# The agent attention and the router logits of an adaptive-norm block, formed from x itself on TensorE

### What is the reference?

```python
x = L0_attn_x                                        # (4, 1024, 256) float32
mod = (silu(L0_c) @ L0_wmod).reshape(4, 6, 1, 256)   # sa, ca, ga, sb, cb, gb: one row of 256 per batch
h = layernorm(x) * (1 + ca) + sa
q, k, v = split(h @ w_qkv.T)                         # 256 columns each
agent = q @ w_conv1                                  # one number per token
agent_attn = softmax((agent * 256**-0.5) @ k)        # (4, 256)
score = softmax(agent_attn @ v.T)                    # (4, 1024)
agent_v = score @ v                                  # (4, 256)
x = x + ga * softmax(agent[:, :, None], axis=-1) * agent_v[:, None, :]
h = layernorm(x) * (1 + cb) + sb
logits = h.reshape(4096, 256) @ Wr.T                 # 48 experts
vals, idx = top_k(logits.T, 128)                     # 128 tokens for each expert
...                                                  # experts on h[idx], then a second block (linear attention, network)
```

### What does the change do?

`setup` and `agent_attention` become one function, `front`, without loops. The modulated rows h of the first attention are no longer formed. x is transposed on TensorE (64 blocks of 128 by 128, copied to SBUF by ScalarE); the dot products of a row are a float32 matmul of that tile with one column; the weighted sums are a float32 matmul of an x tile with one column of coefficients, 128 channels at a time. Mean, reciprocal deviation, gain and shift are applied on small tiles (one number per token, or one column per batch). x comes in four DMAs, one for each batch, ahead of the second modulation weights; the zeroing of the two sums in HBM moves from the logits stage into `front`. The update of x moves from the end of the attention into the logits stage, where ScalarE normalises the rows, TensorE transposes them, ScalarE modulates them in transposed form (as they leave PSUM), TensorE transposes them back and ScalarE copies the rows for the store to HBM; VectorE keeps the update, the statistics and the copy of the logits, and GpSimd only the reciprocal square root.

```diff
-def agent_attention(nc, mk, g):
...
-                    rows = h[:, bass.ds(b * TB, TB), :]
-                    dve.wait_ge(rows_ready, b + 1)
-                    v(dve.tensor_tensor(prod[:], rows, probe[:].unsqueeze(1).to_broadcast([P, TB, D]), ALU.mult))
-                    v(dve.tensor_reduce(agent[:, bass.ds(b * TB, TB)], prod[:], AX.X, ALU.add))
-                    v(dve.tensor_tensor(masked[:, 0], agent[:, bass.ds(b * TB, TB)].unsqueeze(2).to_broadcast([P, TB, B]),
-                                        g.eye_b[:, bass.ds(b, 1), :].to_broadcast([P, TB, B]), ALU.mult))
-                    dve.wait_ge(mix_done, b + 1)
-                    dve.tensor_scalar(masked[:, 1], masked[:, 0], float(D) ** -0.5, None, ALU.mult).then_inc(masked_ready, 1)
...
-                with pool.Fori(0, B) as b:
-                    pool.wait_ge(var_ready, b + 1)
-                    rsqrt_rows(pool, rstd, var, g.minus_half, TB, rstd_ready)
-                    rows = h[:, bass.ds(b * TB, TB), :]
-                    pool.wait_ge(normalised, b + 1)
-                    pool.tensor_tensor(rows, rows, mod[:, bass.ds(b, 1), CA, :].to_broadcast([P, TB, D]), ALU.mult).then_inc(scaled, 1)
-                    pool.wait_ge(scaled, b + 1)
-                    pool.tensor_tensor(rows, rows, mod[:, bass.ds(b, 1), SA, :].to_broadcast([P, TB, D]), ALU.add).then_inc(rows_ready, 1)
...
-                with pe.Fori(0, B) as b:
-                    pe.wait_ge(masked_ready, b + 1)
-                    for j in range(TB):
-                        last = pe.matmul(mix_ps[0:B, bass.ds(b, 1), :], masked[:, 1, j, :], h[:, bass.ds(b * TB + j, 1), :],
-                                         start=(j == 0), stop=(j == TB - 1))
-                    last.then_inc(mix_done, 1)
...
+def front(nc, mk, g, a):
...
+                source = a["L0_attn_x"].rearrange("b (t p) d -> b p t d", p=P)
+                for b in range(B):
+                    sp.dma_start(g.x[:, b * TB:(b + 1) * TB, :], source[b]).then_inc(x_in[b], 16)
...
+                sp.wait_ge(zeroed, 3)
+                for part in g.expert_sums:
+                    for i in range(4):
+                        sp.dma_start(part.rearrange("(i p r) d -> i p (r d)", i=4, p=P)[i], zero[:]).then_inc(zero_out, 16)
...
+                for u in range(KD * NG):
+                    n, k = u // KD, u % KD
+                    act.wait_ge(x_turned, u + 1)
+                    act.activation(xT[:, k, n * GT:(n + 1) * GT], ring[:, u % 4, :], ACT.Copy).then_inc(xT_ready, 1)
...
+                def statistics(b):
+                    tiles = slice(b * TB, (b + 1) * TB)
+                    dve.wait_ge(x_in[b], 16)
+                    layer_norm_stats(v, g.spare, st, mv[:, tiles], var[:, tiles], TB, lambda j: g.x[:, b * TB + j, :], LN_EPS, var_ready)
...
+                def token_dots(products, done):
+                    v(dve.tensor_tensor(by_batch(moved[:]), by_batch(mv[:, :, 0]), per_tile(sums[:, 0:B]), ALU.mult))
+                    dve.wait_ge(done, 1)
+                    v(dve.tensor_tensor(moved[:], products, moved[:], ALU.subtract))
+                    v(dve.tensor_tensor(moved[:], moved[:], rstd[:], ALU.mult))
...
+                for b in range(B):
+                    statistics(b)
...
+                dve.wait_ge(rstd_ready, B)
+                token_dots(DOT, dots_done)
+                v(dve.tensor_tensor(by_batch(pair[:, 1, :]), by_batch(moved[:]), per_tile(sums[:, B:2 * B]), ALU.add))
+                v(dve.tensor_tensor(coef[:], pair[:, 1, :], rstd[:], ALU.mult))
+                dve.sem_inc(coef_ready, 1)
+                v(dve.tensor_tensor(pair[:, 0, :], coef[:], mv[:, :, 0], ALU.mult))
+                dve.sem_inc(pair_ready, 1)
...
+                v(dve.tensor_reduce(totals[:], ALL.rearrange("p (s j) -> p s j", j=TB), AX.X, ALU.add))
+                v(dve.scalar_tensor_tensor(offset[:], shift, float(D) ** -0.5, per_half(totals[:, B:2 * B]), ALU.mult, ALU.mult))
+                dve.wait_ge(mix_done, 1)
+                v(dve.tensor_tensor(mixT[:], halves(MIX), per_half(totals[:, 0:B]), ALU.subtract))
+                v(dve.tensor_tensor(mixT[:], mixT[:], gain, ALU.mult))
+                v(dve.scalar_tensor_tensor(mixT[:], mixT[:], float(D) ** -0.5, offset[:], ALU.mult, ALU.add))
+                dve.sem_inc(mixT_ready, 1)
...
+                def turn_x(n):
+                    pe.wait_ge(x_in[n // 2], 16)
+                    for k in range(KD):
+                        u = KD * n + k
+                        if u >= 4:
+                            pe.wait_ge(xT_ready, u - 3)
+                        for j in range(G):
+                            last = pe.transpose(ring[:, u % 4, j * P:(j + 1) * P], g.x[:, n * G + j, k * P:(k + 1) * P], g.ident[:])
+                        last.then_inc(x_turned, 1)
+                def dots(out, n):
+                    for i in range(n * G, (n + 1) * G):
+                        for k in range(KD):
+                            last = pe.matmul(out[:, i:i + 1], xT[:, k, i * P:(i + 1) * P], probe[:, k, i // TB:i // TB + 1],
+                                             start=(k == 0), stop=(k == KD - 1))
+                    return last
+                def sum_of(out, parts):
+                    for i, part in enumerate(parts):
+                        last = pe.matmul(out, g.ones[:], part, start=(i == 0), stop=(i == len(parts) - 1))
+                    return last
+                def mix(out):
+                    for b in range(B):
+                        for k in range(KD):
+                            for j in range(b * TB, (b + 1) * TB):
+                                last = pe.matmul(out[:, k * B + b:k * B + b + 1], g.x[:, j, k * P:(k + 1) * P], coef[:, j:j + 1],
+                                                 start=(j == b * TB), stop=(j == (b + 1) * TB - 1))
+                    return last
...
+                def mod_rows(l, n):
+                    for k in range(KD):
+                        last = pe.matmul(ring[0:B, n, :], cT[:, l, k, :], wmod[:, l, k, n * 512:(n + 1) * 512],
+                                         start=(k == 0), stop=(k == KD - 1))
+                    if n == 2:
+                        last.then_inc(rows_done, 1)
...
+                for i, s in enumerate((SA, CA, SB, CB)):
+                    for c in range(KD):
+                        for k in range(KD):
+                            at = (i * KD + c) * B
+                            last = pe.matmul(MOD_T[:, at:at + B], wmod[:, 0, k, s * D + c * P:s * D + (c + 1) * P], cT[:, 0, k, :],
+                                             start=(k == 0), stop=(k == KD - 1))
+                last.then_inc(modT_done, 1)
+                turn_x(0)
+                turn_x(1)
+                pe.wait_ge(probed, 1)
+                sum_of(SUM, [probe[:, k, :] for k in range(KD)]).then_inc(sum_done, 1)
+                for n in range(NG):
+                    if n + 2 < NG:
+                        turn_x(n + 2)
+                    pe.wait_ge(xT_ready, KD * (n + 1))
+                    last = dots(DOT, n)
+                last.then_inc(dots_done, 1)
+                for n in range(3):
+                    mod_rows(0, n)
+                pe.wait_ge(pair_ready, 1)
+                sum_of(ALL, [pair[:].rearrange("p i n -> p (i n)")]).then_inc(all_done, 1)
+                pe.wait_ge(coef_ready, 1)
+                mix(MIX).then_inc(mix_done, 1)
+                pe.wait_ge(mixT_ready, 1)
...
+                pe.wait_ge(value_probed, 1)
+                sum_of(SUM2, [probe[:, k, :] for k in range(KD)]).then_inc(sum2_done, 1)
+                for n in range(NG):
+                    last = dots(DOT2, n)
+                last.then_inc(dots2_done, 1)
...
+                pe.wait_ge(peak_ready, 1)
+                pe.transpose(PEAK_T, peak[:], g.ident[:]).then_inc(peak_turned, 1)
+                pe.wait_ge(diag_ready, 1)
+                pe.matmul(PEAKS, g.ones[0:B, :], peak_diag[:], start=True, stop=True).then_inc(peaks_done, 1)
+                mod_rows(1, 2)
+                pe.wait_ge(pair2_ready, 1)
+                sum_of(ALL2, [pair[:].rearrange("p i n -> p (i n)")]).then_inc(all2_done, 1)
+                pe.wait_ge(coef2_ready, 1)
+                mix(MIX2).then_inc(mix2_done, 1)
+                pe.wait_ge(spread_ready, 1)
                 for b in range(B):
                     for k in range(KD):
+                        last = pe.matmul(wide[:, b, :], mixT_b[:, k, b, :], wT[:, 1, k, :], start=(k == 0), stop=(k == KD - 1))
...
+                        def update(n):
+                            for j in range(n * G, (n + 1) * G):
+                                row = g.x[:, j, :]
+                                v.mark(dve.scalar_tensor_tensor(row, g.gated[:, n // 2, :], g.tok[:, j:j + 1], row, ALU.mult, ALU.add))
+                            v.sync()
...
+                        for n in range(NG):
+                            if n + 1 < NG:
```

(201 more changed lines are left out.)

444 lines of the change are left out of this document (144 added, 300 removed).

### Where does the old version spend its time?

How to read it: one execution, slowest core, us unless ns; L and a number is a source line. 1 busy time by engine, 2 the same in 40 slices (tenths; PEclk the granted TensorE clock), 3 DMA queues, 4 the chain that set the end, 5 groups by cost and what they waited for, 6 DMA issues and landing times. The chain is left out here.

```text
span 1869.7 us, 21255 instructions
## 1 busy us (share of the span) xinstructions
PE 1510.4 (81%) x7738; PEld 1225.4 (66%) x7738; DVE 1199.7 (64%) x1856; ACT 541.2 (29%) x765; POOL 352.8 (19%) x362
## 2 busy tenths in 40 slices
PE   3235253059999956999999699999994999999998
PEld 1012113059999955666665588888883888888887
DVE  4753669932222227887873787878772666688885
ACT  0000021013333312322222233333331555455552
POOL 0720230035555520123112500000000000000000
PEclk8567676579999978999999899999995999999999
DMA  6000539029999832111111200001005000000001
GB/s 242 0 0 0 216 117 336 0 69 296 294 296 296 239 87 66 34 34 34 34 56 45 94 0 23 23 23 35 23 12 139 23 23 23 1 1 23 12 23 35
DMA packets 124573, 155.56 MB, mean 83 GB/s; under 512 B 13776, under 2 KB 93384, under 8 KB 123344
## 3 DMA queue, kind: packets, MB, share of 16 engines
q1 hardware_dynamic: 103120, 127.74, 21.1%
q0 software_dynamic: 9216, 12.59, 3.3%
q10 hardware_dynamic: 12160, 14.21, 2.2%
HBM read 120.90 MB, written 33.60 MB: 83 GB/s over the span
## 5 line engine op out<-in xcount | busy, mean ns | idle before, releaser
L2128 PE MATMUL ff_down<-ff_w,ff_hid 128*128 128x256 f32 x1024 | 238.0, 379 | 0.0
L2128 PEld LDWEIGHTS ff_down<-ff_w,ff_hid 128*128 128x128 f32 x1024 | 193.0, 190 | 28.4
L932 PE MATMUL h_ps<-xT,w 128*128 128x128 f32 x1536 | 193.0, 285 | 1.0 <-ACT xT L873 1.0
L932 PEld LDWEIGHTS h_ps<-xT,w 128*128 128x128 f32 x1536 | 186.4, 198 | 1.6 <-issue 0.9
L903 DVE TENSOR_TENSOR pre<-h_ps,b1T 128x1024 f32<-128x1024 f32 x48 | 58.8, 1224 | 178.6 <-PE h_ps L932 178.6
L124 POOL TENSOR_TENSOR ff_rstd<-ff_var,minus_half 128x4 f32<-128x4 f32 x24 | 24.2, 1009 | 705.7 <-DVE ff_var L119 522.2
L967 PE MATMUL k_ring<-w_hi,hT_hi 128*128 128x512 f32 x256 | 118.0, 461 | 9.3 <-DVE hT_lo L1127 6.4
L1308 PE MATMUL k_acc<-wide_rows,hk 128*128 128x512 f32 x256 | 120.9, 604 | 4.2 <-ACT wide_rows L1252 4.2
L2112 PE MATMUL ff_ring<-ff_rowsT_hi,ff_w_hi 128*128 128x512 f32 x256 | 120.8, 472 | 0.0
L967 PE MATMUL q_ring<-w_hi,hT_hi 128*128 128x512 f32 x256 | 109.4, 427 | 8.8 <-PEq L107 6.8
L1597 PE MATMUL q_out_ps<-kv_sums,wide_rows 128*128 128x256 f32 x512 | 115.5, 379 | 0.0
(11 more groups left out here) (325 smaller groups left out, 2977.0 us busy)
## 6 DMA issues: line engine op xcount, KB each, us to landing
w<-in_L_ffn_W_dram SPq DMA_DIRECT2D x48, 1024.0 KB, 5.9
w<-in_L_ffn_W_dram SPq DMA_DIRECT2D x48, 256.0 KB, 6.0
expert_sum_dram<-zero ACTq DMA_DIRECT2D x8, 1024.0 KB, 10.2
b_rows<-in_L_ffn_b_dram SPq DMA_DIRECT2D x48, 128.0 KB, 8.6
x<-in_L_attn_x_dram SPq DMA_DIRECT2D x1, 4096.0 KB, 23.6
h_dram<-hg SPq DMA_DIRECT2D x8, 512.0 KB, 2.9
hk<-expert_sum_dram SPq DMA_DIRECT2D x8, 512.0 KB, 4.5
hT_hi<-expert_sum_dram SPq DMA_DIRECT2D x8, 512.0 KB, 5.3
```

The lines of the kernel that those rows point to most:

```text
L932: last = pe.matmul(h_ps[:, q % 2, s * KD + c, :], w1[:, q, s, k, c::KD], xT[:, q % 2, k, :], start=(k == 0), stop=(k == KD - 1))
L2128: last = pe.matmul(down[:, j // 2, j % 2, :], hid[:, n % 2, c, j * P:(j + 1) * P], w2[n // NG][:, c, :], start=(c == 0), stop=(c == CF - 1))
```

### What were the times without the change?

| | |
|---|---|
| median of 3 runs | 1876.22 us (1874.54 to 1878.06) |
| the profiled execution: its time, its span | 1871.84 us, 1869.7 us |
| mean granted clock of TensorE | 0.896 |
| busy: TensorE, its weight loads, VectorE, ScalarE, GpSimd | 81%, 66%, 64%, 29%, 19% |

### Faster or slower?

Run time went down by 2.8%.

The changed kernel takes 1822.57 us, the median of four runs (1821.07 to 1823.53), against 1875.78 us (1874.54 to 1878.06) for the kernel before: a ratio of 0.9721 with a 95% interval of 0.9705 to 0.9737, 53.2 us less. The profiled execution took 1821.07 us, its span is 1819.3 us, its mean granted clock 0.905.

What follows compares the result with a forecast made beforehand. The work ahead of the selection's first MAX8 was taken to set the gain: front 133 us instead of 187, logits stage 68, MAX8 near 203 instead of 270.3, 67 us gained. Predicted 1811 us, 8 in 10 between 1792 and 1854.

Steps and rivals of the forecast that it cites:

- what the selection's first MAX8 gains, the end gains too: Token selection: nothing behind its first MAX8 is touched, so its earlier start, 203 instead of 270.3 us, shortens the total by 67.
- the price of the one-column phases: Front: each phase of 128 load and matmul pairs, 126 ns a pair, takes 18 us, its start at the lower clock.
- the forecast end of the front: Attention without the update of x: the sum of its terms ends at 133 us instead of 187.
- the smaller terms around them: Front: modulation columns until 17 us, modulation rows from 46 until 52, softmax and probe 9, peaks 7, values and gating 12.
- The lower clock: TensorE at the lower clock in the one-column phases alone: some 1855 us, held quite possible, a third or more.
- The way to a slower kernel: TensorE at 1.2 GHz: phase 31 us, front end near 195, logits stage 81, time 1882 us; slower given 0.05.
- The logits stage: From the front's end to the MAX8: 8 groups of 7 us, 9 ahead, 3 behind, 68 us with the update of 12.8.
- A group: Logits stage: transpose 1.1 to 2, modulate 1.3, transpose back 1.1 to 2, logits 2.75, hand-overs 0.4, about 7 us.
- The chain itself: Logits stage: one group is a chain of transpose, modulate, transpose back, logits and hand-overs, about 7 us.
- the logits term: Logits stage: the logits of one group take 2.75 us (22.0/8).

### Why the prediction came out right in the total and wrong in two of its terms

**The direction and the size of the gain were right.** 1811 us was forecast, with 1792 to 1854 as the range, and 1822.6 was measured. The argument was that what the selection's first MAX8 gains, the end gains too. It held to within 3 us: in the profiled executions the MAX8 came 47.8 us earlier and the end 50.4; the median fell by 53.2 us. That the total came so near is in part luck, as two misses, told below, worked against each other.

**Where the time was saved.** Before, VectorE and GpSimd passed every batch of the modulated rows back and forth, and that attention ended at 186.8 us. The new front ends at 162.2. With this front alone and the old logits stage the kernel took 1848.6 us beside 1873.8, which is half of the gain. The other half is the logits stage: with the update of x it shrank from 83.5 to 60.3 us, 23.2 less. 12.8 of them are the update, before alone on VectorE and now beside TensorE's work. 10.7 lie between the first transpose and the last logits (57.0 us before, 46.3 after): about 6 of these are a wait of VectorE for the first store of rows, which is gone, some 7 come from six groups that take 5.5 us instead of 6.7, and the first and the last group together took 2.5 us more than before.

**The step that failed: the price of the one-column phases.** The new front has four phases (dots and mix, twice) of 128 TensorE instructions, each with a weight load of its own for one moving column. The forecast took 17 to 18 us for each, the price of TensorE at its higher clock but for the start. The three whole ones took 24.4, 26.4 and 24.4 us, and the first dots, interleaved with transposes, ended at 53.1 us instead of 46. Together that is 29.3 us (7.1 + 7.4 + 8.4 + 6.4), which is the whole distance between the forecast end of the front (133 us) and the measured one (162.2); the smaller terms around them missed by about 3 us or less each and nearly cancel.

**The main cause of the missing part is TensorE's clock.** In these phases TensorE and its weight loads had no idle time, and the granted clock was 0.57, 0.52 and 0.57, that is mostly the lower level, 1.2 GHz. As many instructions with the same weight loads, but each column moved 128 times, ran at a clock of 1.00 and took 14.5 us a phase; the front then ended at 109.6 us and the kernel took 1768.4 us, a ratio of 0.9427 where the change has 0.9721. More multiplication for less time can't be a fixed cost of the loads or of the reads. Of the 52.6 us that this front is shorter, 31.6 lie in the three whole phases and 10.6 ahead of the end of the first dots; the other 10.4 lie in the work between the phases, as in the modulation rows with 512 columns behind the first dots (7.3 us in the changed kernel, 5.3 here). With 64 columns two of the three phases ran at 1.00 (14.5 us) and one, the second dots, at 0.52 (26.1 us), for 1782.6 us in all; with a dense stretch of 5.3 us put ahead of that one it too ran at 1.00 and took 14.5 us (1774.0 us). The Trainium skill ("TensorE: Matmul & The Clock Gate", section "What's actually happening") says that a monitor sets the clock by how busy TensorE has been, and names two levels, 1.2 and 2.4 GHz. The traces agree on the levels. They differ if busy is read as the profile's busy time, for the clock fell from 1.00 to 0.50 at about 64 us with TensorE 100% busy before and after; here the measurement decides. The Trainium skill ("TensorE: Matmul & The Clock Gate", section "LDWEIGHTS (loading the stationary operand)") puts a weight load of P columns at about P/1.2 ns, which for 128 columns gives an estimate of 107 ns. That fits the pairs of load and matmul at the higher clock, 113 ns, and not those at the lower, 213 ns.

**The lower clock had been named, with terms too high.** The forecast held it possible, with a third or more of a chance, at 31 us a phase and some 1855 us. Its own terms give more: four phases at 13 us more each are 52 us, so 1863 us, which is above its range. A pair of load and matmul cost 213 ns at the lower clock (3.41 us for 16), not the 245 ns of a transpose that the forecast had taken, and the phases began at the higher level; so they took 29 us more than in the sum and not 52. The way to a slower kernel (1882 us) had the front end near 195 us, where its terms give 192 (133, 52 for the phases and 7 for 64 transposes), and the logits stage at the lower clock, 81 us; this ran at 1.00 from about 180 us on.

**The logits stage was taken 8 to 10 us too long.** The forecast's sum is 68 us, which from 133 leads to 201; it went on with 203, so 70. The stage took 60.3. A group was put at 7 us with TensorE between its two levels. It took 5.5 at a clock of 1.00: transpose 1.09, modulate 1.45, transpose back 1.09, logits 1.92. The chain itself was the right one, and its biggest miss is the logits term, put at 2.75. This miss hid about a third of the other.

**The moved zeroing counts for little in the new stage.** With only the zeroing of the sums in HBM put back into the logits stage, on ScalarE's queue, the kernel took 1825.5 us, a ratio of 0.9744 whose interval (0.9723 to 0.9764) meets that of the change. Nothing waited for a store there; ScalarE spent 8.4 us on issuing eight transfers, and the stage was about 3 us longer. The old stage without the zeroing was not run.

### What carries over to other kernels?

Here matmuls with one moving column behind each weight load were priced by the clock that TensorE got in the phase. So read the granted clock of the stretch and not its busy share, and try the same matmul with the column repeated: here 128 columns cost no more than one at the higher clock (113 against 115 ns a pair) and saved 51.6 us up to the selection. When a stage is rebuilt, price it once for each clock level and ask what dense or sparse work comes ahead of it. A stage that starts with DMA issues on the queue of an engine on its chain can pay for the issuing, whatever becomes of the traffic: here 8.4 us of issuing made the stage about 3 us longer in one trace.

### What did the runs show of the hardware that was not expected?

- TensorE's granted clock was at or near 0.50 for over 20 us without idle time: with one column a load (22 us at 0.50, interleaved with transposes, and 26.3 at 0.52), and once with 64 columns a load (24 us at 0.52). The same 128 instructions with 64 columns ran at 1.00 when 5.3 us of matmuls with 512 columns came directly ahead.
- At a clock of 1.00 a pair of 128x128 float32 load and matmul costs 115 ns with one column (1.84 us for 16), 113 with 64 (14.46/128) and 113 with 128 (14.51/128): up to 128 columns their number does not show in the price. At 0.50 it costs 213 ns with one column.
- Which part of the work the clock follows was not measured by itself: the columns were changed together with the multiplications that they bring (and with the places in PSUM and the order of the mix), and no run moved zeros or changed the loads.
